# Attention in a two-layer kernel: value products grouped at the end of each step, and two of sixteen row maxima per unit through a difference product, relu and a fused pass

### What is the reference?

```python
# b = 4, s = 1024, h = 16 heads of 8
query, key = qt_c + qt_r, kt_c + kt_r
attn = jnp.einsum('bhqd,bhkd->bhqk', query, key) / scale      # scale = 12
attn = jax.nn.softmax(attn, axis=-1)
out = jnp.einsum('bhqk,bhkd->bhqd', attn, value)
```

### What does the change do?

The value products of a step (both halves, 16 instructions) now stand together at the end of TensorE's step, behind its four a_parts and four scores.

For steps 16 to 255 that are a multiple of four (60 steps), the second of the two maxima is taken in another way. TensorE makes only the lower 512 keys of that product in psA, and a step earlier in its order makes upper minus lower as two accumulated products of 512 keys in an entry of the score ring. ScalarE writes the relu of it to memory (into `parts`, which is free by then), and VectorE adds the lower half and takes the maximum in one fused pass over 512 elements. GpSimd makes the negated lower keys once per group. The ring's order is now counted from a table, with these differences as entries between the second and third score of a step.

```diff
+def halved(s, t):
+    return t == 1 and 2 * KC <= s < NSTEPS and s % (KC // 2) == 0
+
+def difference_after(s, j):
+    return s + AHEAD + 1 if j == 1 and halved(s + AHEAD + 1, 1) else None
...
@@ gpsimd
+                    g = v // 2 + 1
+                    if v % 2 == 0 and g < NGRP:
...
+                        pool.tensor_scalar(minus[upper_rows, g % 2, :, :], K[g % NBUF][upper_rows, :, 0:512],
+                                           -1.0, None, ALU.mult).then_inc(minus_ready, 1)
+                        pool.wait_ge(minus_ready, g)
@@ vector
+                        if halved(s, t):
+                            over = beyond[excess_of(s)]
+                            dve.wait_ge(s_out, difference_at(s) + 1)
+                            dve.tensor_tensor_reduce(out=over, in0=psA[t][:, 0:512], in1=over, scale=1.0, scalar=-3.0e38,
+                                                     op0=ALU.add, op1=ALU.max, accum_out=mx[v % 2][:, h, qt:qt + 1]).then_inc(a_max, 1)
+                            continue
                         dve.tensor_reduce(mx[v % 2][:, h, qt:qt + 1], psA[t][:], AX.X, ALU.max).then_inc(a_max, 1)
@@ scalar
+                def beyond_lower(d):
+                    k = difference_at(d)
...
+                    act.wait_ge(s_mm, k + 1)
+                    act.activation(beyond[excess_of(d)], psS[k % 3][:], ACT.Relu).then_inc(s_out, 1)
...
+                        if difference_after(s, j) is not None:
+                            beyond_lower(difference_after(s, j))
@@ tensor
+                    if halved(s, t) and c == 1:
+                        return
...
+                def difference(s):
...
+                    pe.wait_ge(s_out, k - 2)
...
+                    pe.matmul(psS[k % 3][:], Q[g % NBUF][rows, pair, q0:q0 + P], K[g % NBUF][rows, pair, 512:L], start=True, stop=False)
+                    pe.matmul(psS[k % 3][:], Q[g % NBUF][rows, pair, q0:q0 + P], minus[rows, g % 2, pair, :],
+                              start=False, stop=True).then_inc(s_mm, 1)
...
-                        if s >= 1:
-                            values(s - 1, t)
+                        if t == 0 and difference_after(s, 1) is not None:
+                            difference(difference_after(s, 1))
+                    if s >= 1:
+                        for part in range(2):
+                            values(s - 1, part)
```

More of the change, by code:

```diff
@@ L1244, in declare_heads, with ring_order, difference_at, excess_of @@
     M.mp = n.sb("mp", [P, P // (QUAD * 4), QUAD * 4], BF16)
+def halved(s, t):
+    return t == 1 and 2 * KC <= s < NSTEPS and s % (KC // 2) == 0
+def difference_after(s, j):
+    return s + AHEAD + 1 if j == 1 and halved(s + AHEAD + 1, 1) else None
+def ring_order():
+    order = [("turn", 0)]
+    for s in range(WIDE0):
+        for j in range(QUAD):
+            order.append(("score", s, j))
+            if j == 1 and s % KC == TURN and s // KC + 1 < NUNITS:
+                order.append(("turn", s // KC + 1))
+            if difference_after(s, j) is not None:
+                order.append(("difference", difference_after(s, j)))
+    return {entry: k for k, entry in enumerate(order)}
+SCORE_RING = ring_order()
 def score_at(s, j):
-    return 1 + s * QUAD + j + min((s * QUAD + j + (KC - TURN) * QUAD - 2) // (KC * QUAD), NUNITS - 1)
+    return SCORE_RING["score", s, j]
 def turn_at(v):
-    return 0 if v == 0 else score_at((v - 1) * KC + TURN, 1) + 1
+    return SCORE_RING["turn", v]
+def difference_at(s):
+    return SCORE_RING["difference", s]
+def excess_of(s):
+    return s // (KC // 2) % SLOTS
 def fast_before(i):
@@ L1309, in phase_project_attention1 @@
         nk = pt[0][:, 0, :].bitcast(BF16).rearrange("p (c t) -> p c t", c=2)
+        minus = parts[0][0].rearrange("p a (c t) -> p a c t", c=2)
+        beyond = [parts[0][1 + i // 2].rearrange("p c t -> p (c t)").bitcast(F32)[:, i % 2 * 512:(i % 2 + 1) * 512] for i in range(SLOTS)]
+        minus_ready = n.sem("minus_ready")
         excess = [pt[1][:, i, :] for i in range(SLOTS)]
@@ L1431, in _ @@
                     pool.tensor_tensor(mp[:, 2, :], mr[:], mp[:, 1, :], ALU.subtract).then_inc(m_split, 1)
+                    g = v // 2 + 1
+                    if v % 2 == 0 and g < NGRP:
+                        if g == 1:
+                            for qk in range(2):
+                                pool.wait_ge(qk_stored[qk][0], 16 * STORES[qk] * (B // 2))
+                        pool.wait_ge(group_in[g % NBUF], (g // NBUF + 1) * GROUP_IN)
+                        pool.wait_ge(m_split, v + 1)
+                        upper_rows = slice(64, 64 + KROWS)
+                        pool.tensor_scalar(minus[upper_rows, g % 2, :, :], K[g % NBUF][upper_rows, :, 0:512],
+                                           -1.0, None, ALU.mult).then_inc(minus_ready, 1)
+                        pool.wait_ge(minus_ready, g)
             @block.vector
@@ L1608, in above @@
                     act.activation(excess[FAST_SLOT[i]], upper[FAST_SLOT[i]], ACT.Relu).then_inc(r_ready, 1)
+                def beyond_lower(d):
+                    k = difference_at(d)
+                    if d == 2 * KC:
+                        for qk in range(2):
+                            act.wait_ge(qk_stored[qk][0], 16 * STORES[qk] * (B // 2))
+                    act.wait_ge(s_mm, k + 1)
+                    act.activation(beyond[excess_of(d)], psS[k % 3][:], ACT.Relu).then_inc(s_out, 1)
                 for i in range(2 * FAST):
@@ L1691, in a_part @@
                                    K[g % NBUF][rows, pair, c * 512:(c + 1) * 512], start=True, stop=True)
-                    if c == 1:
+                    if c == 1 or halved(s, t):
                         mm.then_inc(a_mm, 1)
+                def difference(s):
+                    g, w, k = s // GSTEPS, s % GSTEPS, difference_at(s)
+                    half, pair, qt, rows = w // KC, (w % KC) // 4, w % 4, slice(64, 64 + KROWS)
+                    q0 = (half * 4 + qt) * P
+                    pe.wait_ge(s_out, k - 2)
+                    if w == 0:
+                        pe.wait_ge(group_in[g % NBUF], (g // NBUF + 1) * GROUP_IN)
+                        pe.wait_ge(minus_ready, g)
+                    pe.matmul(psS[k % 3][:], Q[g % NBUF][rows, pair, q0:q0 + P], K[g % NBUF][rows, pair, 512:L], start=True, stop=False)
+                    pe.matmul(psS[k % 3][:], Q[g % NBUF][rows, pair, q0:q0 + P], minus[rows, g % 2, pair, :],
+                              start=False, stop=True).then_inc(s_mm, 1)
                 def first_operands(s, t):
```

### What did one profiled run look like?

The page is one execution under the profiler, slowest core; times in us unless marked ns, Lnnn a source line. Parts: engine busy times, 40 slices in busy tenths (PEclk is TensorE's granted clock), DMA queues, the critical chain, the costliest instruction groups (busy, mean ns, idle before and its releaser), DMA issues. The chain is left out here.

```text
span 1144.5 us, 23771 instructions
## 1 busy us (share of the span) xinstructions
PE 1040.1 (91%) x9048; PEld 500.3 (44%) x9049; DVE 929.5 (81%) x1461; ACT 788.7 (69%) x1536; POOL 317.3 (28%) x460
## 2 busy tenths in 40 slices
PE   6888699588789999999999999999999989998997
PEld 4787599554322222222222222222222239867755
DVE  7987454478879999999999999999999908666645
ACT  4543433144557999999999999999999994444421
POOL 4731378467620000000000000000000007056464
PEclk9998899878977999999999999999999999899999
DMA  8011266307640100111011101110110000723323
GB/s 247 1 37 38 88 196 183 125 26 192 202 167 3 30 18 15 31 31 30 3 30 31 30 3 30 30 31 15 18 31 3 3 2 1 204 44 85 102 53 95
DMA packets 60695, 71.67 MB, mean 63 GB/s; under 512 B 9892, under 2 KB 39716, under 8 KB 60072
## 3 DMA queue, kind: packets, MB, share of 16 engines
q1 hardware_dynamic: 55784, 60.30, 19.4%
q0 software_dynamic: 4800, 9.86, 3.5%
HBM read 45.02 MB, written 25.05 MB: 61 GB/s over the span
## 5 line engine op out<-in xcount | busy, mean ns | idle before, releaser
L1522 DVE TENSOR_REDUCE mx<-p_psA 128x1 f32<-128x1024 f32 x492 | 563.0, 1218 | 11.4 <-PE p_psA L1690 11.3
L1623 ACT ACTIVATE h<-p_psS 128x512 f32<-128x512 f32 x984 | 528.1, 597 | 35.9 <-PE p_psS L1746 21.1
L1777 PE MATMUL p_acc<-h,p_V 128*32 128x256 f32 x4096 | 325.9, 392 | 14.1 <-ACT attn L1601 13.4
L1746 PE MATMUL p_psS<-Q,K 51*128 51x512 bf16 x984 | 302.4, 384 | 0.9 <-DMA Q<-m_rows 0.9
L1690 PE MATMUL p_psA<-K,Q 48*128 48x512 bf16 x984 | 299.4, 385 | 2.5 <-DVE mx L1522 1.7
L1777 PEld LDWEIGHTS p_acc<-h,p_V 128*32 128x32 f32 x4096 | 82.9, 108 | 208.6 <-ACT h L1623 104.7
L1427 POOL TENSOR_TENSOR mr<-zeros,mx 128x16 f32<-128x16 f32 x32 | 7.1, 223 | 542.3 <-DVE mx L1522 533.0
L1690 PEld LDWEIGHTS p_psA<-K,Q 48*128 48x128 bf16 x984 | 54.5, 94 | 207.6 <-DVE mx L1522 160.3
L1746 PEld LDWEIGHTS p_psS<-Q,K 51*128 51x128 bf16 x984 | 59.9, 93 | 11.0 <-ACT h L1623 9.0
L1108 DVE TENSOR_TENSOR f_h<-f_bank,b 128x512 f32<-128x512 f32 x39 | 27.0, 692 | 40.4 <-PE f_bank L1176 40.4
L1068 ACT ACTIVATE f_h1T<-f_h 128x512 f32<-128x512 f32 x39 | 24.6, 630 | 29.5 <-DVE f_h L1108 29.5
(11 more groups left out here) (366 smaller groups left out, 1521.8 us busy)
## 6 DMA issues: line engine op xcount, KB each, us to landing
f_w<-in_w SPq DMA_DIRECT2D x39, 256.0 KB, 3.1
Q<-q_rows SPq DMA_DIRECT2D x32, 192.0 KB, 4.5
K<-k_rows SPq DMA_DIRECT2D x32, 192.0 KB, 5.0
result<-f_shared_kept SPq DMA_DIRECT2D x11, 256.0 KB, 2.3
result<-f_y SPq DMA_DIRECT2D x9, 256.0 KB, 3.5
hrows<-h SPq DMA_DIRECT2D x4, 516.0 KB, 7.9
x<-in_x SPq DMA_DIRECT2D x4, 512.0 KB, 5.8
w<-in_w SPq DMA_DIRECT2D x1, 2048.0 KB, 8.1
```

Source lines behind the costliest of these rows:

```text
L1522: dve.tensor_reduce(mx[v % 2][:, h, qt:qt + 1], psA[t][:], AX.X, ALU.max).then_inc(a_max, 1)
L1623: act.activation(pt[s % 2][:, head_at(s, j), :], psS[k % 3][:], ACT.Exp, scale=INV_SCALE).then_inc(s_out, 1)
L1746: pe.matmul(psS[k % 3][:], K[g % NBUF][rows, h // 2, kc * P:(kc + 1) * P], Q[g % NBUF][rows, h // 2, half * 512:(half + 1) * 512], start=T ...
L1777: mm = pe.matmul(acc[VW * h:VW * (h + 1), cols], V[:, v0 + h * (HD + 1):v0 + h * (HD + 1) + VW], pt[s % 2][:, h, cols], start=(kc == 0 and ...
```

### How fast was the old version?

| what | value |
|---|---|
| time, three runs | 1148.68 us median |
| profiled execution, time and span | 1146.35 us, 1144.5 us |
| TensorE busy, whole span | 1040.1 us (91%) |
| VectorE busy, whole span | 929.5 us (81%) |
| ScalarE busy, whole span | 788.7 us (69%) |
| from 500 to 900 us (400 us): TensorE, VectorE, ScalarE busy | 389.41, 393.20, 379.55 us |
| granted clock of TensorE in that stretch | 1.00 (2.4 GHz) |
| first GpSimd operation (L1427) of two units in a row | at 601.06 and 619.59 us, so 18.53 us per unit of eight steps |
| fused pass in the first ten steps (L1513), mean | 686 ns |
| copy of acc (L1601) and of turned maxima (L1592), mean | 606 and 262 ns |

### Did it help?

Slower: a run takes 7.3% more time than it did.

The kernel after takes 1234.05 us (median of ten runs, 1225.41 to 1237.49) against 1149.97 us for the kernel before, run beside it (ten runs, 1145.72 to 1152.30). The ratio is 1.073, with a 95% interval from 1.0702 to 1.0758. The change makes the kernel 84.1 us slower.

The account below looks back on a forecast made before the run. The prediction took a chain through the ring of three to bind: 8 x 2.47 + 1.47 + 0.2 = 21.4 us per unit, 2.9 us longer, 87 us in all, giving 1236 us, with a range of 1200 to 1260 us.

Parts of the forecast that it names:

- VectorE as the limit: Kernel before: VectorE sets the pace, sixteen maxima of 1.144 us taking 18.3 us of an 18.53 us unit.
- The chain: Grouped steps: value block, first score, its exponential and fourth score in sequence take 2.47 us per step, against 2.32.
- Steps with one entry more: Steps with a difference or turn: fourth score waits for the second exponential, 0.49 us more, 1.47 us per unit.
- The copy of acc: Once per unit in the grouped kernel: the copy adds some 0.2 us.
- The sum: Whole ring stretch: units of 21.4 us, 2.9 us longer, add 87 us over 30.75 units.
- 2 x 0.98 us for units without differences: First two units: they have no differences, so 2 x 0.98 us comes off the added time.
- VectorE's saving: Sixty halved maxima on VectorE: 60 x 0.45 = 27 us saved, but off the path.
- The way to the other side: Ring's chain shorter than read, VectorE still binds: up to 27 us off, about 1122 us; faster had chance 0.07.

### Why was the prediction right?

The main cause of the 84.1 us is that the grouped value products make each step as long as a chain of waits between TensorE and ScalarE, 2.46 us in place of 2.32. With the grouping alone added to the kernel before, which leaves all the maxima as they were, the kernel took 1205.07 us against 1147.43 us, so 57.6 us come from the grouping.

In what follows a step is the work on 128 keys, with four score products, and a unit is eight steps. The ring is the three PSUM banks psS: TensorE writes scores there, ScalarE reads them for the exponentials, and once per unit the turned maxima go through it too. The value block is the 16 value products of a step, and a half step of the kernel before is two products for maxima, two scores and eight value products. A difference is the upper-minus-lower product of a halved maximum, one more entry of the ring. The stage is the stretch in which the ring runs.

- **What set the pace before.** The prediction took VectorE as the limit, with 18.3 us of maxima in a unit of 18.53 us, and TensorE and ScalarE as nearly as full. That VectorE was the limit missed by a little: TensorE's own order set the pace, and VectorE could have done a unit some 0.4 us faster. These are TensorE's half steps in the kernel before, and then what its products waited for between 500 and 900 us:

```profile
609.29 0.39 PE L1690 MATMUL p_psA<-K,Q 48*128 48x512 bf16 x1
...
610.40 0.39 PE L1690 MATMUL p_psA<-K,Q 48*128 48x512 bf16 x1
...
611.50 0.39 PE L1690 MATMUL p_psA<-K,Q 48*128 48x512 bf16 x1
...
612.55 0.64 PE L1777 MATMUL p_acc<-h,p_V 128*32 128x256 f32 x8 [0.44 <-ACT attn L1601]
613.12 0.39 PE L1690 MATMUL p_psA<-K,Q 48*128 48x512 bf16 x1
```

```profile
PE p_acc L1777 <- ACT attn L1601: 9.7, 22, 0.4
PE p_psS L1746 <- DMA Q<-m_rows: 0.9, 2, 0.5
```

Thirteen of a unit's sixteen half steps take 1.11 us. The two at the turn take 1.27 and 1.25 us, and the one that waits for the copy of acc takes 1.62 us. Together that is the unit's 18.53 us, with no wait for VectorE in it. (In many half steps the profile puts 0.41 us of idle of the weight loads down to VectorE, but the idle is the same 0.41 us where it names nothing, and the half step stays at 1.11 us.) VectorE's maxima follow one another every 1.13 us at the closest, 18.1 us per unit, and in 400 us VectorE waited 6.7 us for TensorE. With only the sixty halved passes and their difference products added, and the value products left in two parts, the kernel was 29.0 us slower, at 1176.47 us: the differences, 0.46 us of TensorE's order each, are 27.6 us of that.

- **The chain.** The prediction gave a step 1.02 us for the value block, 0.48 us from the first score to its exponential, 0.66 us to the release of the fourth score, and 0.31 us to the next value block, 2.47 us in all. The trace after shows 1.00 + 0.49 + 0.65 + 0.32 = 2.46 us. That this is a loop, and not ScalarE's amount of work, was shown by a small copy on ScalarE in each step: ahead of the first exponential it lengthened the kernel to 1282.04 us, behind the fourth it left it at 1233.74 us.
- **Why three entries are too few.** During the value block TensorE makes no scores. ScalarE finishes the three that it has and idles 0.40 us until the next step's first score is there, and the fourth score of a step may not go before the exponential of its first score has ended. The Trainium skill gives 8 PSUM banks per partition (PSUM — Partial Sum Buffer, Specifications (TRN2)). This kernel's tiles take all of them: two psA of two banks, three psS and acc, so a fourth ring entry would need one of those. No run here tried a longer ring, and what one would give is not shown.
- **Steps with one entry more.** The prediction charged 0.49 us to each of three steps per unit, two with a difference and one with a turn. A step with a difference takes 2.96 us after, which is 0.50 more, and from the first exponential of the step with the turn, at 710.42, to the next step's at 713.37 it is 2.95 us. That one entry more costs one more exponential is also what shows that the fourth score waits by its place in the ring.
- **The copy of acc.** It was put at 0.2 us; that step takes 2.60 us, 0.14 us more than an ordinary one.
- **The sum.** The prediction's unit was 21.4 us, the measured one 21.3; its time was 1236 us, the measured one 1234.05. The stage itself grew from 579.2 to 662.9 us. The prediction took off 2 x 0.98 us for units without differences. The sixty differences are made 13 steps ahead of their use and fall on the first 30 of the 30.75 units, so only 1.5 x 0.49 = 0.7 us should have come off. The error is 1.2 us of 87.
- **VectorE's saving.** The prediction put the 27 us off the path, and nothing was gained from them. VectorE's busy time in 400 us fell from 393.20 to 334.06 us, mostly because fewer units fit into them: per unit it fell from 18.2 to 17.8 us. The way to the other side, about 1122 us with VectorE the limit and a shorter chain, is excluded by the 1205.07 us of the grouping alone, which lengthens the step with VectorE's work unchanged.

What the prediction did not split is how much each part costs. The halved passes alone cost 29.0 us and the grouping alone 57.6 us. Their sum, 86.6 us, is near the 84.1 us of both, but the difference work costs time for another reason in each case. With the value products in two parts a difference costs 0.46 us of TensorE's order; with them grouped TensorE waits for the ring anyway, and the cost is one more activation, 0.49 us, ahead of the fourth score. The costs nearly add up because these two sizes happen to be close.

The grouping does spare TensorE time. A block of 16 value instructions lasts 1.00 us to the next product and one of 8 lasts 0.57 us, so by an estimate 0.43 us is the work of eight and 0.14 us the change from one kind of product to the other. Score to value block takes about 0.09 us more than score to score (0.31 against 0.22). One block less per step spares some 0.2 us, and TensorE then stands 0.46 us at the fourth score. The Trainium skill says that changing the tiling mode drains TensorE (TensorEngine Tiling (Array Packing), Key Properties). The 0.14 us and 0.09 us agree with that, though no run here measured the change of mode by itself.

### What carries over to other kernels?

When a producer and a consumer share a ring, count the loop before you group the producer's other work: the grouped block, the first entry's way through the consumer, and the release that lets a later entry go. If that sum is longer than the step, the block sets the pace however much idle time the engines show: here the sum was 2.46 us where the step had been 2.32. Before taking work off the engine with the most busy time by giving some to another, look for the one whose instructions follow one another without a wait. VectorE had the most busy time (393.20 of 400 us), but TensorE's half steps of 1.11 us never waited for it. TensorE had no room for 0.46 us twice per unit, and some 27 us less work on VectorE came with a kernel 29.0 us slower.

### What did the runs show of the hardware?

ScalarE's activations of 512 elements take 0.60 us one by one and follow one another every 0.49 us, so a wait for the end of one sees 0.60 us plus some 0.06 us for the signal, while a row of them costs 0.49 us each. For immediate scale and bias the Trainium skill states 186 ns plus 0.833 ns per element, and for neighbours an overlap of about 93 ns (ScalarE: Activation LUTs, What ACT_TABLE_LOAD costs). By an estimate from that page it would be 0.61 and 0.52 us; the trace has 0.60 and 0.49 us, and the measurement decides. The small copy shows the same: 0.31 us long, it delayed the exponential behind it by only 0.21 us.
